# Two-layer decoder, second attention: the folded queries' high part and rest made together with the rotated queries'

## The diff under test

For heads 1 to 15, ScalarE's fold writes the piece with its offset as fp32 into the upper half of `whole`, beside the sum of the rotated queries in its lower half. Rounding (ScalarE) and rest (GpSimd) then work on all 128 partitions at once. VectorE's rest of the folded queries stays for head 0 alone. The fold no longer waits for the current head's scores, but for GpSimd's last rest of queries; a next piece waits for the fold instead of for VectorE's rest. The copy of one offset column per head (`beta_h`) and its waits are gone.

```diff
         def place_weights(head):
-            done = 9 * head
+            done = 8 * head
...
-                    if rested_by(head, before):
-                        pe.wait_ge(rested, rested_by(head, before))
+                    if folded_by(head, before):
+                        if head:
+                            pe.wait_ge(folded, folded_by(head, before))
+                        else:
+                            pe.wait_ge(rested, folded_by(head, before))
...
-                    pe.wait_ge(rested, 4 * (head + 1))
...
-            def rest(head, piece):
-                slot = q_slot(head, piece // 3)
-                dve.wait_ge(folded, 4 * head + piece // 3 + 1)
-                dve.scalar_tensor_tensor(out=q_lo[latent, slot, :], in0=piece_bank(head, piece)[latent, :], scalar=beta_h[latent, 0:1],
-                                         in1=q_hi[latent, slot, :].bitcast(F32), op0=ALU.add,
-                                         op1=ALU.subtract).then_inc(rested, 1)
+            def rest_first_fold(j):
+                dve.wait_ge(folded, j + 1)
+                dve.scalar_tensor_tensor(out=q_lo[latent, j, :], in0=piece_bank(0, 3 * j + 2)[latent, :],
+                                         scalar=beta[latent, 0:1], in1=q_hi[latent, j, :].bitcast(F32),
+                                         op0=ALU.add, op1=ALU.subtract).then_inc(rested, 1)
...
-                if n < TILES and piece_at(n) is not None:
-                    (rotate, rotate, rest)[piece_at(n) % 3](n // NT + 1, piece_at(n))
+                if n < TILES and piece_at(n) is not None and piece_at(n) % 3 < 2:
+                    rotate(n // NT + 1, piece_at(n))
...
-            def fold(head, piece, halves_scored):
+            def fold(head, piece):
                 j = piece // 3
-                slot = q_slot(head, j)
                 act.wait_ge(piece_ready, 12 * head + piece + 1)
-                act.wait_ge(weights_in, 9 * (head + 1))
+                if (head, j) > (1, 0):
+                    act.wait_ge(rests_done, sums(head, j) - 1)
+                if head:
+                    act.activation(whole[latent, :], piece_bank(head, piece)[latent, :], ACT.Identity,
+                                   bias=beta[latent, head:head + 1]).then_inc(folded, 1)
+                else:
+                    act.activation(q_hi[latent, j, :], piece_bank(head, piece)[latent, :], ACT.Identity,
+                                   bias=beta[latent, 0:1]).then_inc(folded, 1)
+
+            def round_queries(head, j, halves_scored):
+                rows = slice(0, P) if head else rotary
+                act.wait_ge(added_up, sums(head, j) + 1)
+                if head:
+                    act.wait_ge(folded, 4 * head + j + 1)
                 if halves_scored:
                     act.wait_ge(score_ready, halves_scored)
-                act.activation(q_hi[latent, slot, :], piece_bank(head, piece)[latent, :], ACT.Identity,
-                               bias=beta_h[latent, 0:1]).then_inc(folded, 1)
-
-            def round_queries(head, j, halves_scored):
-                act.wait_ge(added_up, sums(head, j) + 1)
-                if halves_scored:
-                    act.wait_ge(score_ready, halves_scored)
-                act.copy(q_hi[rotary, q_slot(head, j), :], whole[rotary, :]).then_inc(round_done, 1)
+                act.copy(q_hi[rows, q_slot(head, j), :], whole[rows, :]).then_inc(round_done, 1)
...
             def take_weights(head):
                 pool.wait_ge(piece_ready, 12 * head)
-                pool.wait_ge(rested, 4 * head)
                 place_weights(head)
-                pool.tensor_copy(beta_h[latent, :], beta[latent, head:head + 1]).then_inc(weights_in, 1)
-                pool.wait_ge(weights_in, 9 * head + 9)
...
-                pool.tensor_tensor(q_lo[rotary, slot, :], whole[rotary, :], q_hi[rotary, slot, :].bitcast(F32),
+                rows = slice(0, P) if head else rotary
+                pool.tensor_tensor(q_lo[rows, slot, :], whole[rows, :], q_hi[rows, slot, :].bitcast(F32),
                                    ALU.subtract).then_inc(rests_done, 1)
```

More of the change, by code:

```diff
@@ L1047, in second_attention @@
         filled, weights_in = sem("b_filled"), sem("b_weights")
-        beta_h = sb(L, "beta_h", [P, 1])
         def place_weights(head):
-            done = 9 * head
+            done = 8 * head
             for r in range(2):
@@ L1081, in prepare @@
             cleared, bt_high, bt_rest, bt_mid = sem("l_cleared"), sem("l_bt_high"), sem("l_bt_rest"), sem("l_bt_mid")
-            qr_low, bt_low, offset = sem("l_qr_low"), sem("l_bt_low"), sem("l_offset")
+            qr_low, bt_low = sem("l_qr_low"), sem("l_bt_low")
             def tensor():
@@ L1227, in vector @@
                 dve.wait_ge(small_ready, 1)
-                dve.tensor_scalar(beta[latent, :], psP[0:C, D:D + NH], -SCALE, None, ALU.mult).then_inc(offset, 1)
+                dve.tensor_scalar(beta[latent, :], psP[0:C, D:D + NH], -SCALE, None, ALU.mult)
                 dve.tensor_tensor(bias_row[:, :], psP[:, 0:D], outb_s[:, :], ALU.add)
@@ L1306, in gpsimd @@
                 place_weights(0)
-                pool.wait_ge(offset, 1)
-                pool.tensor_copy(beta_h[latent, :], beta[latent, 0:1]).then_inc(weights_in, 1)
-                pool.wait_ge(weights_in, 9)
             vector()
@@ L1408, in rotated_by, with folded_by @@
             return 8 * head + 2 * (p // 3) + min(p % 3, 2)
-        def rested_by(head, p):
+        def folded_by(head, p):
             return 4 * head + p // 3
@@ L1462, in project @@
                 if before > 0 or head:
-                    if rested_by(head, before):
-                        pe.wait_ge(rested, rested_by(head, before))
+                    if folded_by(head, before):
[3 more added lines that the diff above has]
+                            pe.wait_ge(rested, folded_by(head, before))
                     pe.wait_ge(rotated, rotated_by(head, before))
                 bank = piece_bank(head, piece)
-                pe.wait_ge(weights_in, 9 * (head + 1))
+                pe.wait_ge(weights_in, 8 * (head + 1))
                 if kind < 2:
@@ L1740, in vector @@
                 first_keys(j)
-                rest(0, 3 * j + 2)
+                rest_first_fold(j)
             rest_first_keys(NB - 1)
@@ L1887, in scalar @@
             for piece in range(2, 12, 3):
-                fold(0, piece, 0)
+                fold(0, piece)
                 round_queries(0, piece // 3, 0)
@@ L1902, in scalar @@
                 if ahead and piece_at(n) is not None and piece_at(n) % 3 == 2:
-                    fold(n // NT + 1, piece_at(n), 2 * (n + 1))
+                    fold(n // NT + 1, piece_at(n))
                 high(n, 1)
@@ L2049, in load_small @@
             def load_small():
-                sp.wait_ge(rested, 4 * NH)
+                sp.wait_ge(folded, 4 * NH)
                 sp.dma_start(had[:, :, :], c_had.rearrange("s p n -> p s n")).then_inc(small_loaded, 16)
```

## The computation

```python
kv_c = _linear(x, d_kv_w, d_kv_b)
k_c = _linear(kv_c, u_k_w, u_k_b).reshape(b, s, H, Dh)
k_r = _linear(kv_c, qr_w, qr_b).reshape(b, s, H, Dr)
q_c_lat = _linear(x, d_q_w, d_q_b)
q_c = _linear(q_c_lat, u_q_w, u_q_b).reshape(b, s, H, Dh)
q_r = _linear(q_c_lat, qr_w, qr_b).reshape(b, s, H, Dr)
...
q_r, k_r = rope(q_r), rope(k_r)          # on the heads' axis
q = jnp.concatenate([q_c, q_r], axis=-1)
k = jnp.concatenate([k_c, k_r], axis=-1)
scores = jnp.einsum('bqhd,bkhd->bhqk', q, k) * scale
probs = jax.nn.softmax(scores, axis=-1)
ctx = jnp.einsum('bhqk,bkhd->bqhd', probs, v).reshape(b, s, H * Dh)
```

## Where the time went without the edit

| | |
|---|---|
| median of 3 runs | 2463.09 us (2462.38 to 2464.02) |
| the profiled execution, its own time | 2466.08 us |
| its span | 2464.7 us |
| PE (TensorE) busy | 2202.6 us, 89% |
| DVE (VectorE) busy | 2136.2 us, 87% |
| ACT (ScalarE) busy | 1825.7 us, 74% |
| POOL (GpSimd) busy | 1074.1 us, 44% |

### Profiler output for the unedited kernel

How to read it: one execution, slowest core, us unless ns; L and a number is a source line. 1 busy time by engine, 2 the same in 40 slices (tenths; PEclk the granted TensorE clock), 3 DMA queues, 4 the chain that set the end, 5 groups by cost and what they waited for, 6 DMA issues and landing times.

```text
span 2464.7 us, 50680 instructions
## 1 busy us (share of the span) xinstructions
PE 2202.6 (89%) x18456; PEld 1585.4 (64%) x18544; DVE 2136.2 (87%) x3182; ACT 1825.7 (74%) x2608; POOL 1074.1 (44%) x1480
## 2 busy tenths in 40 slices
PE   4888888869997899999999999999999999988899
PEld 2444444446655677767767767767777767766687
DVE  6888888769987999999999999999999999987422
ACT  4877777735555788888888888888888888877411
POOL 3312112102224566656656657656656656622200
PEclk9999999979998999999999999999999999999899
DMA  3000000050000799999999999999999999999100
GB/s 129 1 2 2 2 1 2 1 116 1 1 1 1 136 184 193 196 189 187 198 190 193 194 192 192 192 192 189 195 192 194 188 192 192 200 193 192 32 18 18
DMA packets 1119318, 300.69 MB, mean 122 GB/s; under 512 B 1107232, under 2 KB 1116416, under 8 KB 1118208
## 3 DMA queue, kind: packets, MB, share of 16 engines
q1 hardware_dynamic: 1116224, 295.21, 69.3%
q10 hardware_dynamic: 2848, 2.23, 0.3%
HBM read 18.45 MB, written 2.10 MB: 8 GB/s over the span
## 4 chain that ended last, share of the span: by engine, by line
DVE 29%; PE 20%; issue 10%; ACT 4%; DMA 4%; SPq 0%; DVEq 0%; ACTq 0%
DVE lows L1648 13%; DVE parts L1664 13%; DMA partsT<-parts 4%; PE psS L1599 3%; PE psOb L1519 3%; PE psS L1502 2%; PE psS L1503 2%; PE psS L1504 2%; ACT parts L1848 2%; PE psOb L1555 1%; PE psOb L1520 1%; ACT prob L1838 1%; PE psOb L1619 1%; PE psPb L1619 1%; DVE shift L1656 1%
## 5 line engine op out<-in xcount | busy, mean ns | idle before, releaser
L1838 ACT ACTIVATE prob<-psS,shift 128x1024 f32<-128x1024 f32 x512 | 574.6, 1122 | 170.8 <-DVE shift L1656 161.4
L1664 DVE TENSOR_TENSOR parts<-prob,parts 128x1024 f16<-128x1024 f32 x512 | 660.0, 1289 | 22.6 <-ACT parts L1848 19.4
L1648 DVE TENSOR_REDUCE lows<-psS 128x1 f32<-128x1024 f32 x512 | 622.0, 1215 | 5.1 <-PE psS L1504 4.9
L1848 ACT CAST parts<-prob 128x1024 f16<-128x1024 f32 x512 | 536.7, 1048 | 24.4 <-DMA partsT<-parts 20.5
L1502 PE MATMUL psS<-k_hi,q_lo 128*128 128x512 f32 x1024 | 449.9, 439 | 101.1 <-ACT prob L1838 94.2
L1519 PEld LDWEIGHTS psOb<-kv,partsT 128*128 128x128 f16 x4096 | 357.0, 97 | 94.0 <-issue 75.5
L1519 PE MATMUL psOb<-kv,partsT 128*128 128x130 f16 x4096 | 397.0, 221 | 15.9 <-DMA partsT<-parts 15.9
L1503 PE MATMUL psS<-k_lo,q_hi 128*128 128x512 f32 x1024 | 407.3, 398 | 0.0
L1504 PE MATMUL psS<-k_hi,q_hi 128*128 128x512 f32 x1024 | 406.9, 397 | 0.0
L1520 PE MATMUL psOb<-kv,partsT 128*128 128x66 f16 x4096 | 386.9, 193 | 0.0
L1520 PEld LDWEIGHTS psOb<-kv,partsT 128*128 128x128 f16 x4096 | 360.4, 98 | 1.0 <-issue 1.0
(11 more groups left out here) (296 smaller groups left out, 3990.3 us busy)
## 6 DMA issues: line engine op xcount, KB each, us to landing
partsT<-parts SPq DMA_TRANSPOSE x512, 4.8
ef<-in_ewT SPq DMA_DIRECT2D x1, 2048.0 KB, 10.1
rf<-in_rwT SPq DMA_DIRECT2D x1, 2048.0 KB, 10.2
outw_s<-in_outwT SPq DMA_DIRECT2D x1, 2048.0 KB, 8.5
trig<-in_trig SPq DMA_DIRECT2D x2, 1024.0 KB, 10.9
out_x<-ot SPq DMA_DIRECT2D x16, 128.0 KB, 1.7
wug<-in_wupT SPq DMA_DIRECT2D x4, 256.0 KB, 3.5
wug<-in_wgateT SPq DMA_DIRECT2D x4, 256.0 KB, 3.4
```

The source lines that it names most:

```text
L1648: dve.tensor_reduce(lows[:, n % 2, g:g + 1], psS[:, (2 * n + g) % 3, :], AX_X, ALU.min).then_inc(half_min, 1)
L1664: dve.tensor_tensor(parts[:, s, 1, :], prob[:, g, :], parts[:, s, 0, :], ALU.subtract).then_inc(low_done, 1)
L1838: act.activation(prob[:, g, :], psS[:, (2 * n + g) % 3, :], ACT.Exp, bias=shift[:, n % 2:n % 2 + 1], scale=-1.0).then_inc(exp_done, 1)
L1848: act.copy(parts[:, s, 0, :], prob[:, g, :]).then_inc(high_done, 1)
```

## On the chip

New time over old: 0.9906, so faster.

The changed kernel takes 2439.69 us (median of 4 runs, 2436.91 to 2441.37) against 2462.74 us before (4 runs, 2460.75 to 2464.02). The ratio is 0.9906, with a 95% interval of 0.9889 to 0.9923: 23 us less, where 52 were forecast.

What follows compares the result with a forecast made beforehand. VectorE was taken to set the pace in the second attention. 60 rest tiles at 0.87 us less each make 52 us, so 2463 - 52 gives 2411 us, range 2397 to 2430.

Steps and rivals of the forecast that it cites:

- where the kernel is bound, and what was removed: In the second attention VectorE sets the pace, busy 773 of 800 us; 60 rests of 757 ns, 45.4 us, leave it.
- the moved work costs nothing in its new places: ScalarE's fold and rounding and GpSimd's rest keep their durations, though the latter two go from 64 to 128 partitions.
- 0.87 us for each rest, alike in all 60 tiles: Each of the 60 rest tiles in heads 1 to 15 shortens by 0.87 us on average, 52 us in all.
- stay long: GpSimd's two sums still run in the rest tile, so the subtraction there, 1.71 us, should remain lengthy.
- 0.03 us off the mean: Some rest tiles are shorter than the one shown, so its gain of 0.90 us was taken as 0.87 on average.
- step from 6.63 to 5.70 us: The rest tile shown, 6.63 us between shifts, falls to 5.70 us, which the forecast called 0.90 us less.
- a projecting tile is hardly shorter than 5.50 us: TensorE still has the projection in the rest tile, so it should hardly go below a rotating tile's 5.50 us.

## Looking back

### Why the forecast of 2411 us was wrong

**Main cause.** The change took VectorE's rest of the folded queries out of 60 tiles and saved 23 us instead of the forecast 52, because in the 28 tiles that also carry an output product (TensorE's product of an earlier tile's result with the output weights) the freed place is held by GpSimd. VectorE's next long instruction there, the subtraction that makes the rest of the probabilities, stands still until GpSimd's sum of the next keys has ended, 1.6 us after the tile's shift, with the change as without it. Those tiles last 6.61 us in the median before and after. In 25 of the 28 the subtraction of the changed kernel ends 1.08 to 1.10 us behind the key sum; in the three others TensorE's output product was waited for, by 1.2 to 1.8 us. With the rest put back in these 28 tiles alone the kernel took 2444.1 us, 4.4 us more than changed throughout; with the key sum put behind the subtraction these tiles fell to 5.59 us, though TensorE's output product was waited for as long as before.

**Right: where the kernel is bound, and what was removed.** VectorE sets the pace, 60 rests of 757 ns went away, and VectorE lost 60 instructions. The tiles without an output product show what that can bring: 6.21 us became 4.99, since the subtraction now begins 0.1 us ahead of the key sum and it is GpSimd that stands still. About 0.3 of these 1.2 us is the end of a hold (the subtraction took 1.54 us before and takes 1.23 now); the other 0.9 us is the rest itself, which is worth 0.88 us there with GpSimd's work cut short and half of the transposing DMA left out in both kernels.

**Right: the moved work costs nothing in its new places.** ScalarE's rounding went from 608 to 624 ns with twice the partitions, GpSimd's rest from 1281 to 1288, and the fold stayed at 682 to 683.

**Wrong: 0.87 us for each rest, alike in all 60 tiles.** The forecast saw a subtraction of 1.71 us in a rest tile, put it down to GpSimd's two sums, expected it to "stay long", and still took 0.87 us off the tile. That row is not the subtraction behind the rest. It is the later one of the tile, and GpSimd's addition of an output to the residual holds it, in both kernels. The one behind the rest took 1.45 us and was the one that the key sum held. The record of a held instruction begins when it could start and ends about 1.1 us after its holder's end: what stays is the end. Without the rest this subtraction's record begins 0.95 us after the shift instead of 1.24 and lasts 1.71 us instead of 1.45, and its end stays 1.08 to 1.09 us behind the key sum's; the lengths alone do not say this. One tile, of the longer kind, was priced, and the shorter kind of rest tile, 6.21 against 6.61 us, entered as 0.03 us off the mean instead of being explained. (The forecast's own step from 6.63 to 5.70 us is 0.93 and not 0.90 us, 2 us over 60 tiles.)

**Wrong: a projecting tile is hardly shorter than 5.50 us.** That took TensorE's projection for a floor. Tiles with a projection and neither a rotation nor an output product run in 4.98 us once the rest is gone; the 5.50 us belong to tiles in which VectorE rotates.

**Not foreseen: what an earlier VectorE meets in the next tile.** In the changed kernel the tile behind some rest tiles got longer, seven of each of two kinds (tiles and heads counted from 0): in the odd heads the one that begins with the shift of tile 10, from 5.55 to 6.08 us, because a subtraction now meets GpSimd's addition to the residual (1.59 us instead of 1.21 in the median); in the even heads the one that begins with the shift of tile 13, from 4.98 to 5.58 us, because a subtraction now meets GpSimd's rest of the queries (1.94 us instead of 1.21). Both end 1.08 us behind GpSimd's instruction.

**The sum.** The first to the last shift went from 1457.1 to 1429.6 us in the profiles, 27.5 us less. The 28 tiles without an output product gave 28 x 1.2 = 34 us, the 28 with one gave 0 us, the seven and seven tiles behind took back 7 x 0.53 + 7 x 0.60 = 8 us, and the others (the four rest tiles of head 1 among them) gave 1.5 us net. The two profiled executions lie 27.5 us apart, the medians of the runs 23; the 4 us between them lie within the spread from run to run. The forecast had 28 x 0.87 = 24 us where 0 came, which is most of the 29 us that it was out by; the 8 us taken back and the 1.2 us in place of 0.87 nearly cancel.

**How far the cause is settled.** It is not the transposing DMA: with half of it left out in both kernels the change was worth 26.3 us. Nor is GpSimd's hold all that stands between 23 and 52: with GpSimd's work cut to a sixteenth or an eighth of its columns and half of the DMA left out in both kernels, the change was worth 32.8 us, the tiles with an output product fell by 0.29 us and the others by 0.88. What is left in the former is the wait of a reciprocal, the instruction ahead of the subtraction, for TensorE's output product, 0.42 to 0.59 us there, which GpSimd's hold had covered. By the traces the same wait also lets the key sum come first in the changed kernel; this was not tested, since taking the wait away by itself was not tried.

### What to carry to other kernels

Before an instruction of a busy engine is priced by its length, look at the instruction behind it: if its record is longer than its own kind elsewhere, something else holds its end, and the removed one may have run in that shadow for nothing. Sort the tiles by what they carry before averaging, and ask in each kind who comes first at the shared resource. Moving the holder only helps if its new place meets no one: here the key sum put behind the subtraction saved 1.0 us in a tile and cost the next one 1.4.

### What was not expected of the hardware

A tenth of a microsecond decided who waits. In a tile without an output product the subtraction began 0.11 us ahead of GpSimd's key sum and took 1.23 us; in the tiles with one that the key sum held it began 0.13 to 0.65 us behind, and in the closest, 0.13 us behind, it took 2.26 us. The page "SBUF — State Buffer" of the Trainium skill says in the section "Who interferes with whom" that issue order and not the operation decides who blocks. The trace agrees: the key sum took 2.26 us where it came second and 1.27 us where it came first.

The minimum over scores, VectorE's reduction from PSUM, stayed at 1.215 us in the mean in both kernels, whatever GpSimd did.

With GpSimd's work cut short in both kernels, they came within 7 us of each other: ScalarE's wait for the transposing DMA was 61.3 us in the changed kernel and 26.3 us in the one before, and with half of the turning left out the two were 32.8 us apart again.
